# Masks as matmuls, norm, ranks, rotation and the next block's copy on GpSimd, output and router in halves, deeper tile buffers: one attention and mixture-of-experts layer on one core

## The chip, the cores and the metric

The kernel runs on one core of one Trainium2 chip. The metric is device time in microseconds (us), the median of three runs. Engines are named as in the profile: PE (TensorE matmul) and PEld (its weight loads), DVE (VectorE), ACT (ScalarE), POOL (GpSimd, called Pool below), SP (SyncE, which only issues DMAs here).

## The reference

For four sequences of 1024 tokens with 128 features, float32 throughout, the layer is

```
q, k, v = x Wq, x Wk, x Wv            # 16 heads of 8
q, k    = rope(q), rope(k)            # t*cos + rot(t)*sin
a       = softmax(causal(q k^T / sqrt(8))) v
x1      = layernorm(x + a Wo)
g       = softmax(x1 Wr); the two largest of 8, rescaled to sum 1
out     = layernorm(x1 + sum over the two: weight * relu(x1 W1[e]) W2[e])
```

The causal mask sets scores above the diagonal to minus infinity. The 4096 tokens are sorted by expert, so that only the two chosen experts are computed for each.

## The kernel before, in words

**Units and items.** One unit is four heads of one sequence. For a unit the kernel first finds each query's largest score (20 "M" items: PE computes scores, L715, adds a mask by small bf16 matmuls where the block is on the diagonal, L726, and DVE reduces, L981). Then come 20 "E" items: PE computes scores again with the maximum subtracted (L742), ACT takes the exponential (L901), Pool zeroes the upper triangle of the 12 items that are on the diagonal (L1343, an affine select on SBUF), and PE multiplies by the values (L670). M items of one unit run beside E items of the unit before it. "C", "N" copy out and normalise a finished half unit.

**One fixed order.** A planner in plain Python writes one list of steps; every engine walks through the same list in that order and takes the steps that are its own. M, E and most other PE steps write one of three PSUM slots in turn (`slot`, two banks each); PE may refill a slot when DVE or ACT has taken it (`left`). Every engine's queue is in order, so a wait holds all that stands behind it.

**Sections.** First a section with units 0 and 1 of sequence 0; then a loop of three rounds, each with units 2 and 3 of sequence b and units 0 and 1 of sequence b+1; then units 2 and 3 of the last sequence and the expert tiles. In the profiled execution the loop rounds start at about 140, 312 and 485 us, the last two units at 661 and the tiles at 714.

**What a round carries beside the units.**
- Unit 2: the next sequence's projections. "X" copies x to `vraw` (DVE, L1040); P.0 transposes it (PE, L688; ACT copies it out, L885); P.1 and P.2 are x Wq and x rotated-Wq, P.3 and P.4 the same for k (L697). DVE multiplies each from PSUM by cos or sin into `tcos`, `tsin` (L959, L961); "G" adds them on Pool (L523), cuts the high bits on DVE (L525) and subtracts on Pool (L528). "SQ" stores q (two DMAs) and k (four DMAs) to DRAM (L546, SP), q first. "SK" loads the stacked rows of one unit (ten DMAs, L556 and L558) once all six stores have landed.
- Unit 3: the first M items of the next sequence (M0.0), which need that load.
- Unit 0 (of sequence b+1): "AT", "O" (attention output projection; DVE adds x, L1003), "L" layer norm of sequence b (DVE L502 to L513 and L1012, with the squares and the power on Pool, L488 and L493), "XT", "LG" (router logits).
- Units 0 and 1: "R", 24 small DVE steps that choose two experts (L1120 on); "CT", prefix counts by matmul; "K", 16 small DVE steps that turn counts into rows (L1170 on); "S", 16 indirect scatter DMAs issued by Pool (L1357); "F", Pool waits until they have landed.

**Tiles.** After attention come 78 tiles of 128 rows, 55 for the first three sequences and 23 for the last. For tile k SP loads rows (`load_tile`, L601), PE transposes (L796), DVE copies (L1049), ACT picks W1 (L876), PE multiplies (L807), ACT applies relu (L921), PE multiplies by W2 (L822), DVE scales (L1061), Pool scatters to `y_rows` (L1378). Loads are issued 6 tiles ahead; there are 8 input buffers (`XB`) and 4 output buffers (`y`, `SB`). Beside the first tiles stands the last sequence's chain AT to S; its table of tiles ("B", "BT") makes SP issue eight DMAs (`row_tails`, L584) between two tile loads. "Z" steps sum and normalise finished sequences (L1064 on).

Of the kernel before, what the change touches and what calls it, by code (L numbers as in the profile page):

```python
# [81 lines left out]
LN_STEPS, CHOICE_STEPS, RANK_STEPS, SPLIT_STEPS, TABLE_STEPS = 6, 24, 16, 3, 25  # L82
# [3 lines left out]
LOADS_AHEAD = 6  # L86
# [49 lines left out]
def projection_plan():  # L136

    p = lambda *ms: [("P", 1, 0, m) for m in ms]
    split = lambda which, i: [("G", 1, which, i)]
    return {0: p(0), 1: p(1), 2: p(2), 4: split(0, 0), 5: p(3), 6: split(0, 1) + split(0, 2), 7: p(4),  # L140
            8: [("SQ", 1, 0, 0)] + split(1, 0), 10: split(1, 1) + split(1, 2), 11: p(5),
            12: [("SQ", 1, 0, 1), ("SK", 1, 0, 0)]}


def ending(db):

    one = lambda kind, m=0: (kind, db, 0, m)
    ln = [one("L", i) for i in range(LN_STEPS)]
# [48 lines left out]
def steps_before():  # L197

    steps = [("P", 1, 0, m) for m in range(3)] + [("G", 1, 0, i) for i in range(SPLIT_STEPS)] + [("SQ", 1, 0, 0)]
    steps += [("P", 1, 0, 3), ("P", 1, 0, 4)] + [("G", 1, 1, i) for i in range(SPLIT_STEPS)] + [("SQ", 1, 0, 1)]  # L200
# [17 lines left out]
def beside_tiles(one):  # L218
# [33 lines left out]
def build(nc, x, Wq, Wk, Wv, Wo, Wr, W1, W2, cos, sin, out):  # L252
# [11 lines left out]
    RT, RT_CNT = CHOICE_STEPS + RANK_STEPS, 17  # L264
# [11 lines left out]
    with ctx:  # L276
# [56 lines left out]
        xnext = vraw  # L333
        vaug = [sb(f"vaug{g}", [P, NT, G, 32]) for g in range(NG)]
# [3 lines left out]
        stk_at = nc.sbuf_base  # L338
# [26 lines left out]
        XB, SB = 8, 4  # L365
# [1048 lines left out]
```

## Time and profile before

| what | value |
|---|---|
| three runs | 949.78, 953.15, 961.97 us; median 953.15 |
| profiled execution | 947.57 us, span 945.5 us, mean granted clock 0.863 |
| PE / PEld | 752.8 / 444.4 us busy (80% / 47%) |
| DVE / ACT / POOL | 575.9 / 431.7 / 318.5 us busy (61% / 46% / 34%) |
| L901, exponentials | x320, 298.6 us |
| L981, maxima | x320, 352.2 us |
| L1343, masks on Pool | x192, 93.0 us |
| L1357, L1378, scatters issued by Pool | x64 and x78, 0.96 to 1.02 us each |
| chain that ended last | PE 46%, DVE 17%, issue 12%, DMA 6%, POOL 6%, SPq 5%, ACT 5% |

Busy shares are averages over stages with different limits, and matmul ends are modelled, so a busy PE is not a PE at its peak. The granted clock is the share of 2.4 GHz that TensorE was granted; its lower level of 1.2 GHz reads 0.5.

### The profile page before, as it was taken

The numbers are of one execution on the slowest core, as the hardware profiler recorded it, in microseconds if no ns is written. First come the engines' busy times: TensorE is split into PE (matmuls) and PEld (weight loads), VectorE is DVE, ScalarE is ACT, GpSimd is POOL, SyncE is SP. The second block draws the span as 40 slices with busy tenths as digits, with TensorE's granted clock in tenths as the row PEclk, the third lists the DMA queues.
The fourth block names the chain that finished last, engine by engine and source line by source line (L and its number), as shares of the span: only waits on it lengthen the run. The fifth ranks groups of instructions, "written<-read, shape, count | busy, mean of one in ns | idle before, by whom it ended". The sixth has DMA issues, their size and how long they took to land.

```text
span 945.5 us, 19150 instructions
## 1 busy us (share of the span) xinstructions
PE 752.8 (80%) x6454; PEld 444.4 (47%) x6454; DVE 575.9 (61%) x974; ACT 431.7 (46%) x537; POOL 318.5 (34%) x417
## 2 busy tenths in 40 slices
PE   5059988879878888988878799878998799698770
PEld 3034434434433443444333344434437699698770
DVE  4667775758787375977746477776753245123642
ACT  1003653736535254644433555435686356364430
POOL 7101213312217232121534212227122436655651
PEclk9555999989978798997879879778999899799885
DMA  7780000543001035210001622001201112325322
GB/s 253 211 121 2 2 2 2 165 73 80 1 2 44 6 121 104 53 41 2 30 21 46 172 54 47 1 2 49 90 21 48 40 50 78 97 69 144 92 85 85
DMA packets 50892, 61.60 MB, mean 65 GB/s; under 512 B 7568, under 2 KB 36240, under 8 KB 50800
## 3 DMA queue, kind: packets, MB, share of 16 engines
q1 hardware_dynamic: 46256, 50.99, 21.8%
q0 software_dynamic: 4544, 9.38, 2.8%
q8 instruction: 58, 0.95, 0.4%
q14 instruction: 34, 0.28, 0.1%
HBM read 33.77 MB, written 26.05 MB: 63 GB/s over the span
## 4 chain that ended last, share of the span: by engine, by line
PE 46%; DVE 17%; issue 12%; DMA 6%; POOL 6%; SPq 5%; ACT 5%; ACTq 0%; POOLq 0%; DVEq 0%
PE opsum L670 10%; DVE negm L981 8%; PE slot L742 8%; PE slot L715 6%; PE slot L807 6%; ACT probs L901 3%; PE opsum L822 3%; PE slot L822 3%; DMA k_dram<-parts 3%; SPq L556 2%; PE slot L697 2%; PE slot L726 2%; PE slot L748 2%; POOL wide_rope L523 2%; DMA early<-k_dram 1%
## 5 line engine op out<-in xcount | busy, mean ns | idle before, releaser
L901 ACT ACTIVATE probs<-slot 128x1024 f32<-128x1024 f32 (+1 forms) x320 | 298.6, 939 | 354.6 <-PE slot L742 353.1
L981 DVE TENSOR_REDUCE negm<-slot 128x2 f32<-128x1024 f32 (+2 forms) x320 | 352.2, 1115 | 113.1 <-PE slot L726 73.8
L1343 POOL TENSOR_SCALAR_AFFINE_SELECT probs<-probs 128x256 f32<-128x256 f32 (+1 forms) x192 | 93.0, 486 | 406.9 <-ACT probs L901 406.1
L670 PE MATMUL opsum<-probs,vaug 128*32 128x256 f32 (+3 forms) x2304 | 202.0, 427 | 4.2 <-POOL probs L1343 2.5
L715 PE MATMUL slot<-early,stq 62*128 62x512 f32 (+3 forms) x384 | 81.5, 456 | 45.1 <-issue 23.6
L1378 POOL DMA_INDIRECT y_rows<-xT,xins x78 | 79.1, 1015 | 86.3 <-DVE xT L1061 73.3
L742 PE MATMUL slot<-stq,early 64*128 64x512 f32 (+3 forms) x384 | 85.3, 470 | 27.4 <-DVE negm L981 18.3
L807 PE MATMUL slot<-xinT,parts 128*128 128x128 f32 x624 | 89.8, 291 | 11.4 <-DVE xinT L1049 11.2
L715 PE MATMUL slot<-stk,stq 62*128 62x512 f32 (+3 forms) x384 | 75.7, 423 | 23.0 <-DVE negm L981 15.0
L807 PEld LDWEIGHTS slot<-xinT,parts 128*128 128x128 f32 x624 | 82.4, 206 | 13.4 <-DVE xinT L1049 12.9
L742 PE MATMUL slot<-stq,stk 64*128 64x512 f32 (+3 forms) x384 | 80.1, 442 | 7.6 <-DVE tcos L959 2.6
L742 PEld LDWEIGHTS slot<-stq,early 64*128 64x128 f32 x384 | 37.1, 205 | 102.5 <-issue 63.4
L670 PEld LDWEIGHTS opsum<-probs,vaug 128*32 128x32 f32 x2304 | 48.1, 112 | 63.2 <-issue 43.8
L921 ACT ACTIVATE parts<-slot 128x512 f32<-128x512 f32 x78 | 46.5, 596 | 63.3 <-PE slot L807 63.3
L715 PEld LDWEIGHTS slot<-early,stq 62*128 62x128 f32 x384 | 41.1, 225 | 63.5 <-issue 26.9
L742 PEld LDWEIGHTS slot<-stq,stk 64*128 64x128 f32 x384 | 35.4, 196 | 70.3 <-issue 44.7
L726 PE MATMUL slot<-maskb,pickb 64*128 64x128 bf16 (+2 forms) x768 | 64.2, 251 | 0.0
L715 PEld LDWEIGHTS slot<-stk,stq 62*128 62x128 f32 x384 | 38.5, 210 | 48.8 <-DVE negm L981 19.9
L822 PE MATMUL slot<-w2s,parts 128*128 x312 | 45.3, 292 | 10.1 <-ACT parts L921 10.0
L876 ACT ACTIVATE parts<-w1s 128x512 f32 x78 | 49.1, 629 | 9.0 <-issue 3.2
L822 PEld LDWEIGHTS slot<-w2s,parts 128*128 128x128 f32 x312 | 41.3, 206 | 11.2 <-issue 11.2
L822 PE MATMUL opsum<-w2s,parts 128*128 x312 | 43.9, 286 | 1.2 <-ACT parts L921 1.2
(164 smaller groups left out, 722.0 us busy)
## 6 DMA issues: line engine op xcount, KB each, us to landing
k_dram<-parts SPq DMA_DIRECT2D x16, 512.0 KB, 5.9
stq<-q_dram SPq DMA_DIRECT2D x128, 64.0 KB, 3.5
xins<-x_rows SPq DMA_DIRECT2D x78, 65.0 KB, 1.8
q_dram<-parts SPq DMA_DIRECT2D x8, 512.0 KB, 4.4
early<-k_dram SPq DMA_DIRECT2D x16, 256.0 KB, 4.7
stk<-k_dram SPq DMA_DIRECT2D x16, 256.0 KB, 4.0
yk<-y_rows SPq DMA_DIRECT2D x8, 512.0 KB, 4.9
w1s<-in_L_ffn_W_dram SPq DMA_DIRECT2D x1, 2048.0 KB, 8.9
```

The costliest lines, as they stand in the source:

```text
L670: mm = nc.tensor.matmul(opsum[half][32 * h:32 * h + 32, 512 - w + first:512 - w + last], vaug[g][:, j, h, :], probs[k % RING][:, bank, col ...
L715: mm = nc.tensor.matmul(ps[:, bank, col:col + keys], stq[g][rows, half, j, P * (i % 4):P * (i % 4) + P].bitcast(F32R), stk[g][rows, j, 512 ...
L726: mm = nc.tensor.matmul(on[:, :, keys - P + after:keys], pickb[rows, k, :], maskb[rows, k, after:].unsqueeze(1).to_broadcast([TILE_ROWS, p ...
L742: mm = nc.tensor.matmul(ps[:, bank, col:col + w], stk[g][rows, h // 2, P * j:P * j + P].bitcast(F32R), stq[g][rows, half, h // 2, 512 - w: ...
L807: mm = nc.tensor.matmul(hid_ps[k % 2][:, P * c:P * c + P], w1e[k % SB][:, P * c:P * c + P], xinT[k % SB][:, :], start=True, stop=True, ski ...
L822: mm = nc.tensor.matmul(y_ps[k % 2], hid[k % SB][:, P * c:P * c + P], w2s[:, bass.ds(e, 1), c, :], start=(c == 0), stop=(c == FC - 1))
L876: nc.scalar.activation(w1e[k % SB], w1s[:, bass.ds(e, 1), :].rearrange("p e f -> p (e f)"), ACT.Copy).then_inc(w1_there, 1)
L901: nc.scalar.activation(probs[m % RING][:, :, 0:wide], slot[s][:, :, 0:wide], ACT.Exp, scale=SCALE).then_inc(left[s], 1)
L921: nc.scalar.activation(hid[(m - 2) % SB], hid_ps[m % 2], ACT.Relu).then_inc(hid_out, 1)
L981: nc.vector.tensor_reduce(dst, src, AX.X, ALU.max, negate=True).then_inc(left[s], 1)
L1343: nc.gpsimd.affine_select(out=v, in_=v, compare_op=ALU.is_ge, fill=0.0, base=0, pattern=pattern, channel_multiplier=-1).then_inc(masked, 1)
L1378: nc.gpsimd.indirect_dma_start(y_rows, bass.IndirectOffsetOnAxis(ap=xin[k % XB][:, D:D + 1].bitcast(U32), axis=0), y[k % SB], None).then_i ...
```

## The change

- **Mask.** The affine selects on Pool go. A diagonal E item gets four more matmuls into its slot (maskb as weights, a 64-column piece of pickb moving). PE no longer waits for Pool before L670.
- **Rotation.** In the rounds ACT copies P.1 to P.4 from PSUM to `tcos` and `tsin`, and Pool multiplies them by cos and sin before it adds. k is now made and stored first, q last.
- **Layer norm.** In the rounds the subtraction, the product and the copy back to `xall` move from DVE to Pool; the two reductions stay on DVE. "O" and "LG" are two halves each.
- **Choice and ranks.** R loses two steps and is spread three to an item; "CT" moves from item 2 to item 9 of unit 1; K runs on Pool (its two reductions as three small adds each), and all of S follows it there.
- **X** moves from DVE to Pool, where it is the first step of the round, behind F of the round before.
- **Tiles.** Loads 10 ahead, 16 input buffers, 8 output buffers; the layer norm steps of the last sequence stand further apart, with the squares and the power sent to Pool earlier.

```diff
-LN_STEPS, CHOICE_STEPS, RANK_STEPS, SPLIT_STEPS, TABLE_STEPS = 6, 24, 16, 3, 25
+LN_STEPS, CHOICE_STEPS, RANK_STEPS, SPLIT_STEPS, TABLE_STEPS = 7, 22, 16, 3, 25
-LOADS_AHEAD = 6
+LOADS_AHEAD = 10
...
-    return {0: p(0), 1: p(1), 2: p(2), 4: split(0, 0), 5: p(3), 6: split(0, 1) + split(0, 2), 7: p(4),
-            8: [("SQ", 1, 0, 0)] + split(1, 0), 10: split(1, 1) + split(1, 2), 11: p(5),
-            12: [("SQ", 1, 0, 1), ("SK", 1, 0, 0)]}
+    return {0: p(0), 1: p(3), 2: p(4), 3: split(1, 0), 5: split(1, 1) + split(1, 2) + p(1), 6: p(2),
+            7: [("SQ", 1, 0, 1)] + split(0, 0), 9: split(0, 1) + split(0, 2), 10: p(5),
+            11: [("SQ", 1, 0, 0), ("SK", 1, 0, 0)]}
...
-    frame0 = {5: [one("AT")], 7: [one("O")], 8: ln[0:3], 11: ln[3:5], 13: ln[5:6], 15: [one("XT")], 16: [one("LG")],
-              17: choice[0:6], 18: choice[6:12], 19: choice[12:18]}
-    frame1 = merge({0: choice[18:24], 2: [one("CT")], NE - 1: [one("F")]},
-                   {3 + i: rank[4 * i:4 * i + 4] for i in range(4)},
-                   {6 + i: scatter[2 * i:2 * i + 2] for i in range(4)}, {10 + i: [scatter[8 + i]] for i in range(8)})
+    frame0 = {5: [one("AT")], 7: [one("O", 0)], 8: [one("O", 1), one("L", 0), one("L", 1), one("L", 2), one("LS")],
+              13: [one("L", 3), one("L", 4), one("LP"), one("L", 5), one("L", 6)], 18: [one("XT")], 19: [one("LG", 0)]}
+    frame1 = merge({0: [one("LG", 1)], 9: [one("CT")] + rank + scatter, NE - 1: [one("F")]},
+                   {1 + i: choice[3 * i:3 * i + 3] for i in range(8)})
...
-    chain = {0: [("N", 0, NG - 1, 1)], 2: [one("AT")], 4: [one("O")], 5: [one("L", 0)], 6: [one("L", 1), one("L", 2)],
-             8: [one("L", 3)], 9: [one("L", 4)], 11: [one("L", 5)], 13: [one("XT")], 15: [one("LG")], 23: [one("CT")]}
-    choice = {16 + i: [one("R", m) for m in range(max(0, 4 * i - 2), min(4 * i + 2, CHOICE_STEPS))] for i in range(7)}
+    chain = {0: [("N", 0, NG - 1, 1)], 2: [one("AT")], 4: [one("O", 0)], 5: [one("O", 1)], 6: [one("L", 0), one("L", 1)],
+             7: [one("L", 2), one("LS")], 9: [one("L", 3)], 10: [one("L", 4), one("LP")], 12: [one("L", 5)], 13: [one("L", 6)],
+             14: [one("XT")], 16: [one("LG", 0)], 17: [one("LG", 1)], 23: [one("CT")]}
+    choice = {18 + i: [one("R", m) for m in range(max(0, 5 * i - 2), min(5 * i + 3, CHOICE_STEPS))] for i in range(5)}
...
-        XB, SB = 8, 4
+        XB, SB, YB = 16, 4, 8
...
+        xins = over("xins", [P, XB, DW], vaug_at)
...
+                eng.wait_ge(ln_pow, b + 1)
+                eng.wait_ge(x1_free, b + 1)
+                settled()
+                v.tensor_tensor(x1[0][:, :, 0:D], res, bc(stat[:, 3, :]), ALU.mult).then_inc(x1_done, 1)
             else:
-                dve.wait_ge(ln_pow, k + 1)
+                eng.wait_ge(x1_done, b + 1)
+                settled()
+                v.tensor_copy(xall[:, tokens(b), :], x1[0][:, :, 0:D]).then_inc(x1_kept, 1)
...
+        def fold(eng, v, settled, b, m, out_, in_, scratch, op):
+
+
+            if isinstance(b, int):
+                return v.tensor_reduce(out_, in_, AX.X, op)
+            four, two = scratch[:, :, 0:4], scratch[:, :, 4:6]
+            v.tensor_tensor(four, in_[:, :, 0:4], in_[:, :, 4:8], op).then_inc(folded, 1)
+            eng.wait_ge(folded, 2 * (FOLDS * b + m) + 1)
+            settled()
+            v.tensor_tensor(two, four[:, :, 0:2], four[:, :, 2:4], op).then_inc(folded, 1)
+            eng.wait_ge(folded, 2 * (FOLDS * b + m) + 2)
+            settled()
+            return v.tensor_tensor(out_, two[:, :, 0], two[:, :, 1], op)
...
-                    sp.wait_ge(y_stored[k % SB], 16 * ((k - XB) // SB + 1))
+                    sp.wait_ge(y_stored[(k - XB) % YB], 16 * ((k - XB) // YB + 1))
...
-                if first == 0 and DIAGONAL[PV_LAST[n]]:
-                    pe.wait_ge(masked, sum(DIAGONAL) * u + sum(DIAGONAL[:PV_LAST[n] + 1]))
...
+                                              start=col == 0, stop=not DIAGONAL[m], skip_group_check=True)
+                    if DIAGONAL[m]:
+
+                        pairs = len(heads) // 2
+                        for k in range(2):
+                            queries = slice(TILE_ROWS * k, TILE_ROWS * k + TILE_ROWS)
+                            for a in range(2):
+                                rows = slice(TILE_ROWS * a, TILE_ROWS * a + TILE_ROWS)
+                                on = ps[:, a, 0:pairs * w].rearrange("p (j q) -> p j q", j=pairs)
+                                mm = nc.tensor.matmul(on[:, :, queries], maskb[rows, k, :],
+                                                      pickb[rows, k, queries].unsqueeze(1).to_broadcast([TILE_ROWS, pairs, TILE_ROWS]),
+                                                      start=False, stop=k == 1, skip_group_check=True)
...
-                            late = part == 1 or DIAGONAL[item] and PV_PARTS[group] == 1
+                            late = part == 1
...
+                    if kind == "P" and 1 <= m < 5 and steps is not before:
+                        if m in (1, 3):
+
+                            act.wait_ge(split_chain, SPLIT_STEPS * (2 * (b + db) + (0 if m == 1 else -1)) + 1)
+                        act.wait_ge(filled[s], used + 1)
+                        nc.scalar.activation((tsin, tcos)[m % 2][:, :], flat, ACT.Copy).then_inc(left[s], 1)
...
+                    if kind == "L" and (steps is tail or m in (0, 1, 3)):
+                        layer_norm(dve, nc.vector, settled, b, m)
...
-                            taken(pool, b, steps, "P", 1, 0, 2 * g + 2)
+                            for at, (t, angle) in enumerate(((tcos, cosT), (tsin, sinT))):
+                                taken(pool, b, steps, "P", 1, 0, 2 * g + 1 + at)
+                                settled()
+                                nc.gpsimd.tensor_tensor(t[:, :], t[:, :], angle[:, :], ALU.mult).then_inc(turned, 1)
+                            pool.wait_ge(turned, 4 * b + 4 - 2 * g)
+                            settled()
+                    if kind == "X":
+
+                        pool.wait_ge(x_rest_in, 16)
+
+                        pool.wait_ge(vaug_done, NG * (b + 1))
+                        settled()
+                        nc.gpsimd.tensor_copy(xnext[:, :, :], xall[:, tokens(b + 1), :]).then_inc(xnext_done, 1)
...
+                    if kind == "L" and steps is body and m not in (0, 1, 3):
+                        layer_norm(pool, nc.gpsimd, settled, b, m)
+                    if kind == "LS":
+                        norm_squares(pool, settled, b, res, sq)
+                    if kind == "LP":
+                        norm_power(pool, settled, b)
+                    if kind == "K" and steps is body:
+                        rank(pool, nc.gpsimd, settled, b, m)
```

## Rows read from the trace of the kernel before

**Rows 1.** Windows by stage: us, PE, PEld, DVE, ACT, POOL busy (count), clock, DMA, GB/s.

```profile
71.60:140.00 68.40, 62.92 (x585) 28.86 (x589) 54.37 (x68) 36.05 (x41) 10.81 (x22) 0.85 0.01 2
...
365.60:464.00 98.40, 85.92 (x767) 41.11 (x767) 74.57 (x127) 47.53 (x54) 21.72 (x36) 0.85 0.16 33
...
714.00:945.50 231.50, 173.21 (x1396) 168.40 (x1395) 87.89 (x261) 100.78 (x165) 115.44 (x105) 0.87 0.28 80
```

**Rows 2.** Windows, exponentials of L901 alone: us, ACT busy (count), clock, DMA, GB/s.

```profile
108.90:138.90 30.00, 18.68 (x20) 1.00 0.01 2
365.60:464.00 98.40, 42.27 (x45) 0.85 0.16 33
```

**Rows 3.** Chain in order of time, 336 to 370 us: start, length, what.

```profile
345.06 2.37 POOL parts L528
...
350.53 5.84 DMA k_dram<-parts
...
360.73 4.83 DMA early<-k_dram
```

**Rows 4.** Timeline of PE, 360 to 368 us: start, length, instruction, idle before it.

```profile
365.61 0.69 PE L715 MATMUL slot<-early,stq 62*128 62x128 f32 x4 [4.28 <-DMA early<-k_dram]
```

**Rows 5.** Timeline of PE at the hand-over, 460 to 492 us.

```profile
464.05 0.64 PE L742 MATMUL slot<-stq,early 64*128 64x512 f32 x2
...
485.54 0.69 PE L715 MATMUL slot<-stk,stq 62*128 62x128 f32 x4 [2.85 <-issue]
...
487.04 1.97 PE L688 MATMUL slot<-ident,vraw 128*128 128x128 f32 x8
```

**Rows 6.** Timeline of POOL, 455 to 500 us: first and last of 16 scatters.

```profile
459.25 1.08 POOL L1357 DMA_INDIRECT x_rows<-x,xr  x1 [5.29 <-DVE xr L1191]
...
479.59 0.97 POOL L1357 DMA_INDIRECT x_rows<-wide_rope,xr  x1 [0.18 <-issue]
```

**Rows 7.** Groups by shape, whole span: count, busy us, mean ns, idle before.

```profile
L523 POOL TENSOR_TENSOR wide_rope<-tcos,tsin 128x1024 f32<-128x1024 f32 x6 | 14.2, 2370 | 5.8 <-DVE tsin L961 5.8
...
L959 DVE TENSOR_TENSOR tcos<-slot,cosT 128x1024 f32<-128x1024 f32 x8 | 9.8, 1224 | 17.9 <-POOL wide_rope L523 9.0 <-PE slot L697 8.9
...
L885 ACT ACTIVATE xT<-slot 128x1024 f32<-128x1024 f32 x4 | 4.1, 1024 | 6.8 <-PE slot L688 6.8
...
L1300 POOL MEMSET vaug<- 128x1024 f32 x4 | 3.6, 953 | 0.0
...
L1293 POOL TENSOR_SCALAR first_rows<-tile_no 128x8 f32<-128x8 f32 x2 | 0.4, 196 | 0.2
```

**Rows 8.** Source L1177, one small step of K on DVE: ns min/median/max, starts.

```profile
L1177 DVE TENSOR_TENSOR run<-run,before_it x32: 154/166/634, 274.9 to 785.0; 128x8 f32<-128x8 f32 x32
```

**Rows 9.** Timeline of PE, 131.5 to 134.5 us: an M item without mask.

```profile
132.48 0.40 PE L715 MATMUL slot<-stk,stq 62*128 62x512 f32 x2
132.81 0.64 PE L670 MATMUL opsum<-probs,vaug 128*32 128x256 f32 x8
```

**Rows 10.** Timeline of PE, 136 to 137.5 us: an M item with mask.

```profile
136.45 0.39 PE L715 MATMUL slot<-stk,stq 62*128 62x512 f32 x2
...
136.88 0.53 PE L670 MATMUL opsum<-probs,vaug 128*32 128x192 f32 x8
```

**Rows 11.** Costliest groups of the page: the mask matmuls of the M items.

```profile
L726 PE MATMUL slot<-maskb,pickb 64*128 64x128 bf16 (+2 forms) x768 | 64.2, 251 | 0.0
```

**Rows 12.** Waits, whole span: engine, line, releaser; us in total, times, longest.

```profile
DVE stat L510 <- POOL wide_rope L488: 3.7, 1, 3.7
...
DVE x L1012 <- POOL stat L493: 3.5, 1, 3.5
```

**Rows 13.** Timeline of SP, 808 to 821 us.

```profile
810.43 8.47 SPq L584 DMA_DIRECT2D x_rows<-blank  x8
```

**Rows 14.** Timeline of PE, 806 to 826 us: the first work after the gap.

```profile
822.09 0.48 PE L796 MATMUL slot<-ident,xins 128*128 128x128 f32 x1 [8.52 <-DMA xins<-x_rows]
```

**Rows 15.** Timeline of PE, 860 to 886 us: tiles beside the first Z steps.

```profile
871.23 2.08 PE L807 MATMUL slot<-xinT,parts 128*128 128x128 f32 x8 [3.27 <-DVE xinT L1049]
```

More of the change, by code:

```diff
@@ L424, in build @@
         rt_exp = sem("rt_exp")
+        folded = sem("folded")
+        turned = sem("turned")
         scattered = sem("scattered")
@@ L436, in build @@
         y_out = sem("y_out")
-        y_stored = [sem(f"y_stored{i}") for i in range(SB)]
+        y_stored = [sem(f"y_stored{i}") for i in range(YB)]
         yk_in = [sem(f"yk_in{b}") for b in range(B)]
@@ new lines, in rank @@
+        def rank(eng, v, settled, b, m):
+            cut, ex, g, cand, tmp = (x[:, :, :] for x in rt)
+            if m == 0:
+                taken(eng, b, steps_with(b), "CT", 0, 0, 0)
+            eng.wait_ge(rt_chain, RT * b + CHOICE_STEPS + m)
+            settled()
+            if m < NT:
+                ins = v.tensor_tensor(run[:, m + 1, :], run[:, m, :], before_it[:, 1, m, :], ALU.add)
+            elif m == 8:
+                ins = v.tensor_tensor(g, before_it[:, 0], run[:, 0:NT, :], ALU.add)
+            elif m == 9:
+                ins = v.tensor_copy(run[:, 0, :], run[:, NT, :])
+            elif m == 10:
+                ins = v.tensor_tensor(cand, g, over_tiles(first_rows[:, int(isinstance(b, int)), :]), ALU.add)
+            elif m == 11:
+                ins = v.tensor_tensor(ex, cand, cut, ALU.mult)
+            elif m == 12:
+                ins = v.tensor_tensor(g, cand, tmp, ALU.mult)
+            elif m in (13, 14):
+                ins = fold(eng, v, settled, b, m - 13, row_f[:, m - 13, :], ex if m == 13 else g, cand, ALU.add)
+            else:
+                ins = v.tensor_copy(xr[:, :, :], row_f[:, :, :])
+            ins.then_inc(rt_chain, 1)
@@ L517, in split_step @@
         def split_step(eng, ops, bb, which, m):
-            if m or which or not isinstance(bb, int):
-                eng.wait_ge(split_chain, SPLIT_STEPS * (2 * bb + which) + m)
+            if m or not which or not isinstance(bb, int):
+                eng.wait_ge(split_chain, SPLIT_STEPS * (2 * bb + 1 - which) + m)
             if m == 0:
@@ L605, in load_sums @@
                 tiles = ALL_TILES if b == B - 1 else GROUP_TILES[0]
-                for i in range(SB):
-                    sp.wait_ge(y_stored[i], 16 * len(range(i, tiles, SB)))
+                for i in range(YB):
+                    sp.wait_ge(y_stored[i], 16 * len(range(i, tiles, YB)))
                 for k in range(2):
@@ L757, in fill @@
                 elif kind == "LG":
-                    taken(pe, b, steps, "XT", 0, 0, 0)
-                    pe.wait_ge(wr_in, 16)
-                    for t in range(NT):
+                    if m == 0:
+                        taken(pe, b, steps, "XT", 0, 0, 0)
+                        pe.wait_ge(wr_in, 16)
+                    for t in range(4 * m, 4 * m + 4):
                         mm = nc.tensor.matmul(ps[:, 0, E * t:E * t + E], attnT[:, P * t:P * t + P], wr[:, :],
@@ L770, in fill @@
                 elif kind == "O":
-                    taken(pe, b, steps, "AT", 0, 0, 0)
-                    for t in range(NT):
+                    if m == 0:
+                        taken(pe, b, steps, "AT", 0, 0, 0)
+                    for t in range(4 * m, 4 * m + 4):
                         mm = nc.tensor.matmul(at(t), attnT[:, P * t:P * t + P], wo[:, :], start=True, stop=True,
@@ L951, in section @@
                     flat = ps[:, :, :].rearrange("p a c -> p (a c)")
-                    if kind == "P" and 1 <= m < 5:
+                    if kind == "P" and 1 <= m < 5 and steps is before:
                         dve.wait_ge(filled[s], used + 1)
-                        if m in (1, 3) and not (steps is before and m == 1):
-                            which = (m - 3) // 2
-                            dve.wait_ge(split_chain, SPLIT_STEPS * (2 * (b + db) + which) + 1)
+                        if m in (1, 3) and not (steps is before and m == 3):
+                            dve.wait_ge(split_chain, SPLIT_STEPS * (2 * (b + db) + (0 if m == 1 else -1)) + 1)
                         if m % 2:
@@ L961, in section @@
                             nc.vector.tensor_tensor(tsin[:, :], flat, sinT[:, :], ALU.mult).then_inc(left[s], 1)
-                    if kind == "SQ" and steps is before and m == 1:
+                    if kind == "SQ" and steps is before and m == 0:
                         for unit in range(1, NG):
```

230 lines of the change are left out of this document (88 added, 142 removed).

## The prediction, made before the change was run

> **What bounds the kernel now.** I read the windows by stage first, then the chain of waits in each stage, then timelines at the places where PE is idle. There are three regimes.
>
> Where units run without anything beside them PE is the bound: it is busy 62.92 of 68.40 us [rows 1], and 20 items take 30.0 us at a granted clock of 1.00 [rows 2]. In a round the same work is slowed. From the end of the stack load to item 9 of unit 1, 45 items take 98.4 us, where the undisturbed pace would need 45 x 1.5 = 67.5, and the clock falls to 0.85 [rows 2]. The 31 us over are what norm, choice and ranks cost: the work of DVE in the same queue as the maxima (74.57 us busy there [rows 1]), some 7 us of matmuls of their own, and the slower clock.
>
> Second, unit 2 to unit 3 is one serial chain: projections, rotation, stores, stack load, M0.0. The last subtraction starts at 345.06, the stores land at 356.37, the stack at 365.56 [rows 3], and PE stands 4.28 us for it [rows 4].
>
> Third, the tiles, 231.5 us [rows 1]. PE waits there through DVE, once for the squares on Pool and once for the power, 3.7 and 3.5 us [rows 12]; while SP issues the eight DMAs of the table, 8.47 us [rows 13], loads stop and PE is idle 8.52 us [rows 14].
>
> **The change, step by step.** The terms are set against the profiled execution, 947.6 us, of which 945.5 is the span.
>
> *Masks, 192 items.* On Pool they cost PE little, since PE was given other work. On PE the nearest row is the M item's mask. A 512-column M item without mask lets the next matmul start after 132.81 - 132.48 = 0.33 us, one with mask after 136.88 - 136.45 = 0.43 [rows 9, 10]: 0.10 us. An E mask has 64 + 64 columns per pair of heads against 128 + 64 there, but four of twelve items have two pairs; I take 0.11 us, 1.3 us a unit. The first two units and the last two are bound by PE, so they pay most of it: +2 and +1.5. In a round, 24 of the 48 fall into the 98.4 us, 2.6 us; most others lie under a wait named below. The bounds are 0 and 64.2 / 192 = 0.33 us, if the busy time of the M masks [rows 11] were their price.
>
> *Rotation and store order.* DVE loses four products of 1.22 us a round and ACT gains four copies of 1.02, as for xT; Pool gains four products, 2.37 each as its sum [rows 7]. Pool does cos product, sin product, sum and subtraction for k, then for q: 8 x 2.37 = 19 us, with DVE's cut between. The second pair starts right behind the first, so Pool ends at about the time it does now or 3 us before. Behind it stand two stores and not four (the k stores, twice the bytes, are already out), 3 us less than the 345.06 + 2.37 to 356.37 that they take now. At most the 4.28 us wait goes, with the slow restart behind it; after that PE's own arrival is the bound. I take -3.5 a round; bounds -5 and +2 (no overlap: 9.5 us of products for 4.9, less the 3 us). Two new waits could stop more. ACT's copy of P.1 waits for Pool's k sum with exponentials queued behind it, but by order the sum ends before P.1 is filled. DVE's cut waits for Pool's sum with maxima behind it, as now.
>
> *Norm, choice, ranks in the 98.4 us.* DVE loses two operations of 1.2 us, a copy of 0.7, K at 16 x 0.2 (0.17 the median of one [rows 8], a little more for the wide ones) and two R steps: 7.5 us. PE is freed of waits on masks too, about 1 us. Against that stand the 2.6 us of masks. DVE and PE share the bound here, so I take -6 a round; bounds -11 (the clock comes back as well) and +2 (DVE was not the limit). Pool's norm, two steps of 2.37 and three shorter ones, ends before XT, which now stands at item 18.
>
> A rule speaks against moving work to Pool. One small DVE addition lasted 0.63 us where 0.17 is usual [rows 8], while a mask ran on Pool. The Trainium skill (GPSIMD Engine Reference, Specifications) says that Pool shares its SBUF interfaces with VectorE and contends with VectorE instructions that have two SBUF inputs. Pool's masks, 48 x 0.49 = 23 us a round, go, and about as much comes in, but in pieces of 2.4 us. If each of the twelve splits of maxima a round met such a piece one time in six and waited half of it, that is 12 x 1.2 / 6 = 2.4 us a round, +7 in all. I take 0, since Pool's busy time a round hardly changes, and keep the 7 for the range.
>
> *The hand-over between rounds.* This is what the change pays. Now S starts at 459.25, and X, on DVE, waits for none of it. After it, Pool does CT's ranks, S, F and then X in order, and P.0 on PE waits for X with the whole of unit 2 queued behind. Item 9 of unit 1 is filled at 464.05 [rows 5]; CT and its copy put K's start at 465.5. K is 20 dependent Pool steps: 0.20 us for a small one [rows 7] plus as much for the wait between them, 8 us. S takes 479.59 - 459.25 = 20.3 us from first to last start now [rows 6], with four masks in it; without them 15 spaces of about 1.27, 19.1 in all, and 1 us to start: the last starts at 493.6. For the landing of the last and Pool's branch back I take 2.9 us, as long as PE's own branch [rows 5]: 496.5. X itself is a 1024-wide copy, between the 0.95 us of a memset and the 2.37 of a sum [rows 7]; I take 1.3. So P.0 starts near 498, now 487.04 [rows 5]: +11. PE's own branch, 2.85 us, lies under it. It happens twice (the first round has no S before it, the third hands over to the last units, which have no X): +22. Bounds 8 and 16 each: K steps at 0.25 or 0.6 us.
>
> *Tiles.* Squares and power go to Pool a tile earlier and DVE asks for them one or two tiles later: both waits of [rows 12] go, and the slow restart after the first, -8. With ten loads ahead PE has tiles enough for the eight DMAs of the table; the 8.52 us gap goes, and the slow tile behind it (0.48 us for a transpose there [rows 14]): -10.5. What is late next is Pool: an S and a y scatter for each tile take it longer than PE needs, so it falls behind over 16 tiles; eight output buffers hold what four did not. The first sums are asked for earlier, so part of the 3.27 us wait [rows 15] goes: -2.5. Together -21; bounds -28 and -10.
>
> **Sum**: 947.6 + 2 + 1.5 - 3 x 3.5 - 3 x 6 + 22 - 21 = 923.6 us. The median of the runs before lies 5.6 above their profiled execution; I put the median after 2.4 above its sum, **926 us**.
>
> **The rivals.**
> 1. *Masks cost their busy time* (slower). Place: the slot of each diagonal E item on PE. Price 0.33 us x 192 = 64 us, of which 15 are in my sum: 926 + 49 = 975. For it: PE is busy 92% in plain units. Against it: starts, not busy times, tell the spacing, and those say 0.10. It decides from about 0.35 us an item. The Trainium skill (Trainium Kernel Development and Optimization, Performance Expectations) calls matmul busy time a bad metric, as matmuls are pipelined; by it this rival falls.
> 2. *Pool's chain at the hand-over is longer*: each K step 0.8 us. 8 us more, twice: 942. For it: no row shows a dependent pair of small steps on Pool. Against it: the 0.20 us row.
> 3. *The buffers do not do what they say*: SP is held at the table or the last scatters anyhow, and the gap of [rows 14] stays: 937.
> 4. *The hand-over is hidden*: K and S end sooner than PE gets through unit 1 and the branch. 926 - 22 = 904. Against it: the 16 scatters alone are nearly as long as the 23 us from 464.05 to 487.04.
>
> **How the numbers follow.** Forecast 0.50 (its own range 908 to 938), rival 1 0.08, rival 2 0.17, rival 3 0.12, rival 4 0.13. Low: rival 4 with better rounds, 896. High: rival 2 with little gain in the tiles, 958; rival 1 is left out. A measurement of this kernel tells about 2% from no change, 934 and 972 against 953.15. Faster: most of the forecast and rival 4, a little of 2 and 3, 0.62; slower: rival 1 and the worst of 2, 0.11; the rest 0.27.
>
> **What would show it.** In the profile after: a wait of PE at L688 for Pool's copy of 9 to 14 us in the second and third round and none in the first; no wait at L715 for the stack load; four extra L726-like matmuls a diagonal E item with E to next start longer by 0.1; the 98.4 us stretch near 92; no gap of 8 us near tile 41; the tiles 21 us shorter. The prediction is wrong if P.0 does not wait, or if the plain units grow by more than 2 us each.

## The result and the profile after

The changed kernel takes **899.42 us** (median of four runs, 898.43 to 900.61) against 951.64 us for the kernel before in the same comparison (949.78 to 961.97): a ratio of 0.9431, 95% interval 0.9361 to 0.9501. The forecast was 926. The sign was right, the gain was nearly twice as large (52 us for 27), and most of the surplus came in one stretch, the norm, choice and ranks of the rounds. Of the four runs of experiment 9 below one was slow, the profiled one at 919.84 us, and its median and ratio there are those of the other three.

The head of the page after: busy time by engine, then the granted clock in 40 slices, then the chain that ended last.

```profile
span 897.7 us, 20239 instructions
PE 726.9 (81%) x7222; PEld 446.8 (50%) x7222; DVE 549.2 (61%) x899; ACT 444.5 (50%) x549; POOL 286.6 (32%) x312
...
PEclk9556899899999699999977999999999999998885
...
PE 51%; issue 13%; POOL 11%; DVE 10%; ACT 7%; SPq 3%; DMA 3%; POOLq 1%; ACTq 0%; DVEq 0%
```

DVE, 17% of the chain before, is down to 10%, and POOL, 6% before, is up to 11%, which fits a hand-over that now runs through Pool. The mean granted clock rose from 0.863 to 0.903.

The windows that answer to [rows 1], from M0.0 to item 9 of unit 1 in the second round, and the tiles (us, PE, PEld, DVE, ACT, POOL busy, clock, DMA, GB/s):

```profile
359.20:443.50 84.30, 76.95 (x867) 40.45 (x865) 67.33 (x106) 48.47 (x55) 8.95 (x7) 0.98 0.14 29
682.90:897.70 214.80, 167.57 (x1404) 163.08 (x1396) 90.75 (x261) 101.31 (x167) 114.36 (x104) 0.90 0.30 86
```

The stretch of 98.40 us became 84.30. DVE's busy time fell by 7.2 us in it, near the 7.5 that the prediction counted, but the stretch fell by 14.1. PE did a hundred matmuls more in it, and was still busy for 9.0 us less (85.92, then 76.95), at a clock of 0.98 in place of 0.85; its idle time fell by 5.1 (12.5, then 7.4).

To put every microsecond in its place I took the starts of the 320 exponentials in both traces as landmarks ("2.0" is item 0 of unit 2). The two traces differ by 47.8 us, less than the medians, because the profiled execution of the kernel before (947.57 us) was quicker than its four runs. Differences after minus before, us:

| stretch | round 1 | round 2 | round 3 | in all | forecast |
|---|---|---|---|---|---|
| start to the end of the first two units | | | | +0.5 | +2 |
| 2.0 to 3.4 (projections, rotation, stores, stack) | -4.7 | | | | -3.5 a round |
| the same with the hand-over in it | | +5.8 | +4.2 | | |
| 3.4 to 0.0 | +0.9 | +0.3 | -2.1 | -0.8 | |
| 0.0 to 1.0 (norm) | -5.0 | -6.1 | -6.2 | -17.3 | |
| 1.0 to 1.9 (choice, ranks) | -5.6 | -5.8 | -6.2 | -17.7 | |
| the three stretches from 3.4 to 1.9 together | | | | -35.8 | -18 |
| 1.9 to the end of the round | -0.9 | 0.0 | -0.9 | -1.8 | 0 |
| last two units | | | | +1.8 | +1.5 |
| tiles | | | | -17.8 | -21 |

In rounds 2 and 3 the stores and the hand-over lie in one stretch. There item 3.0 to 3.4 alone fell from 10.5 and 11.3 us to 4.4 each, while 2.0 to 3.0 grew by 11.8 and 11.1.

The hand-over is what was forecast. PE at the start of the second and the third round, and Pool before the second; these answer to [rows 5, 6]:

```profile
297.21 0.69 PE L821 MATMUL slot<-stk,stq 62*128 62x128 f32 x4 [2.97 <-issue]
...
310.37 1.94 PE L794 MATMUL slot<-ident,vraw 128*128 128x128 f32 x8 [11.45 <-POOL vraw L1357]
...
477.23 1.94 PE L794 MATMUL slot<-ident,vraw 128*128 128x128 f32 x8 [10.72 <-POOL vraw L1357]
```

```profile
277.72 0.20 POOL L608 TENSOR_TENSOR run<-run,before_it 128x8 f32<-128x8 f32 x1 [25.57 <-DVE before_it L1141]
278.10 0.20 POOL L608 TENSOR_TENSOR run<-run,before_it 128x8 f32<-128x8 f32 x1 [0.18 <-POOL run L608]
...
286.83 1.24 POOL L1381 DMA_INDIRECT x_rows<-x,xr  x1 [1.09 <-issue]
...
306.07 0.96 POOL L1381 DMA_INDIRECT x_rows<-wide_rope,xr  x1 [0.30 <-issue]
309.19 1.04 POOL L1357 COPY vraw<-xall 128x1024 f32 x1 [2.16 <-DMA x_rows<-wide_rope,xr]
```

P.0 waits for Pool's copy 11.45 us in the second round and 10.72 in the third. A dependent small Pool step is 0.20 us and 0.18 of wait, as estimated; a scatter with its space is 1.28 (15 of them from 286.83 to 306.07); the copy 1.04. M0.0, which waited 4.28 us for the stack in [rows 4], starts without a wait:

```profile
359.18 0.42 PE L821 MATMUL slot<-early,stq 62*128 62x128 f32 x4
```

### The profile page after: what moved, and what is told of

The parts are those of the page before. It is cut to its first block, busy times and chain, and to the rows that moved or that the text cites. A ratio compares the mean times of both kernels' runs of the same rounds, so it can differ in the third digit from the quotient of the medians.

```text
span 897.7 us, 20239 instructions
## 1 busy us (share of the span) xinstructions
PE 726.9 (81%) x7222; PEld 446.8 (50%) x7222; DVE 549.2 (61%) x899; ACT 444.5 (50%) x549; POOL 286.6 (32%) x312
## 4 chain that ended last, share of the span: by engine, by line
PE 51%; issue 13%; POOL 11%; DVE 10%; ACT 7%; SPq 3%; DMA 3%; POOLq 1%; ACTq 0%; DVEq 0%
PE opsum L776 14%; PE slot L848 10%; PE slot L821 8%; DVE negm L1105 6%; ACT probs L1026 5%; POOL x_rows L1381 4%; PE slot L926 4%; POOL y_rows L1402 3%; PE opsum L941 2%; PE slot L941 2%; PE slot L832 2%; PE slot L803 2%; PE slot L865 2%; SPq L664 1%; PE slot L859 1%
## 5 line engine op out<-in xcount | busy, mean ns | idle before, releaser
L776 PE MATMUL opsum<-probs,vaug 128*32 128x256 f32 (+3 forms) x2304 | 186.0, 408 | 3.5 <-ACT probs L1026 3.4
L821 PE MATMUL slot<-early,stq 62*128 62x512 f32 (+3 forms) x384 | 78.7, 440 | 33.0 <-issue 26.7
L848 PE MATMUL slot<-stq,early 64*128 64x512 f32 (+3 forms) x384 | 79.8, 440 | 20.9 <-DVE negm L1105 9.3
L926 PE MATMUL slot<-xinT,parts 128*128 128x128 f32 x624 | 87.1, 285 | 7.3 <-DVE xinT L1153 7.1
L926 PEld LDWEIGHTS slot<-xinT,parts 128*128 128x128 f32 x624 | 79.4, 199 | 9.3 <-DVE xinT L1153 8.7
L821 PEld LDWEIGHTS slot<-early,stq 62*128 62x128 f32 x384 | 37.0, 204 | 48.3 <-issue 28.3
L832 PE MATMUL slot<-maskb,pickb 64*128 64x128 bf16 (+2 forms) x768 | 59.3, 235 | 0.0
L1345 POOL TENSOR_TENSOR tcos<-tcos,cosT 128x1024 f32<-128x1024 f32 x6 | 14.1, 2348 | 136.4 <-ACT tcos L1010 136.4
L510 POOL TENSOR_TENSOR rest<-rest,stat 128x1024 f32<-128x1024 f32 x3 | 5.7, 1898 | 147.7 <-DVE stat L506 147.7
L859 PE MATMUL slot<-pickb,maskb 64*128 64x64 bf16 (+1 forms) x768 | 48.7, 206 | 0.0
```

Source lines behind the costliest of these rows:

```text
L776: mm = nc.tensor.matmul(opsum[half][32 * h:32 * h + 32, 512 - w + first:512 - w + last], vaug[g][:, j, h, :], probs[k % RING][:, bank, col ...
L821: mm = nc.tensor.matmul(ps[:, bank, col:col + keys], stq[g][rows, half, j, P * (i % 4):P * (i % 4) + P].bitcast(F32R), stk[g][rows, j, 512 ...
L832: mm = nc.tensor.matmul(on[:, :, keys - P + after:keys], pickb[rows, k, :], maskb[rows, k, after:].unsqueeze(1).to_broadcast([TILE_ROWS, p ...
L848: mm = nc.tensor.matmul(ps[:, bank, col:col + w], stk[g][rows, h // 2, P * j:P * j + P].bitcast(F32R), stq[g][rows, half, h // 2, 512 - w: ...
L859: mm = nc.tensor.matmul(on[:, :, queries], maskb[rows, k, :], pickb[rows, k, queries].unsqueeze(1).to_broadcast([TILE_ROWS, pairs, TILE_RO ...
L926: mm = nc.tensor.matmul(hid_ps[k % 2][:, P * c:P * c + P], w1e[k % SB][:, P * c:P * c + P], xinT[k % SB][:, :], start=True, stop=True, ski ...
```

## The experiments

The experiments set three theories against each other. T1 is the prediction's price: work moved off DVE is worth its own time. T2 says that beside the maxima it is worth about twice its time, since PE then stands, and runs on at a lower clock. T3 says that the masks' way over Pool was itself dear, so that moving them is a gain. Each run has its own runs of the kernel before beside it (medians 952.5 to 953.5), which the ratios refer to; differences to the kernel after set medians of different comparisons side by side.

**1. Only the masks moved**, on the kernel before.

```diff
-                if first == 0 and DIAGONAL[PV_LAST[n]]:
-                    pe.wait_ge(masked, sum(DIAGONAL) * u + sum(DIAGONAL[:PV_LAST[n] + 1]))
...
+                    if DIAGONAL[m]:
...
+                                mm = nc.tensor.matmul(on[:, :, queries], maskb[rows, k, :],
...
-                        nc.gpsimd.affine_select(out=v, in_=v, compare_op=ALU.is_ge, fill=0.0, base=0,
```

> The kernel before with one part of the change: the masks of the E items as matmuls, none on Pool. Theory 1 (what moved off DVE is worth its own DVE time, and masks are a small cost): 1.3 us more in each of the four plain units and about 2.6 in the long stretch of each round, less some 8 us of waits for Pool: 0 to +8 us, 948 to 956 profiled. Theory 3 (the masks' way over Pool, its delay and its meeting of DVE, was what slowed the rounds): 15 us or more faster, 933 or less.

Measured: 936.04 us, ratio 0.9826 (0.9778 to 0.9875). Moving the masks alone is a gain of 17 us by the medians, 1.25 to 2.2% by the interval, where the prediction charged some 11 for them. In the first round 3.0 to 3.4 fell from 11.9 to 9.3, in the second 10.5 to 8.1, in the third 11.3 to 8.6, and 1.0 to 1.9 fell by 1.1, 5.6 and 2.7. T1's sign is wrong and T3's is right, but T3's bound (933 or less) was missed: the profiled execution took 938.06. Against the trace before, 3.4 to 0.0 grew by 5.5 in three rounds and the tiles by 5.0; why is open.

**2. The E masks left out of the kernel after** (the output lacks them; M masks stay).

```diff
-                    if DIAGONAL[m]:
+                    if False:
```

> The changed kernel with the mask matmuls of the E items left out, so scores above the diagonal are not masked. It prices the masks where they are now. By the spacing of starts (0.11 us an item, part of it under other waits): 10 to 20 us faster than 899, about 885. By the busy time of such matmuls (0.33 us an item): 50 us or more faster.

Measured: 902.65 us, ratio 0.9482: not faster than with them (899.42). In the kernel after they are, in its costliest groups,

```profile
L859 PE MATMUL slot<-pickb,maskb 64*128 64x64 bf16 (+1 forms) x768 | 48.7, 206 | 0.0
```

48.7 us of busy time, and leaving them out gave nothing, where 10 to 20 us were expected. Where the clock is 1.00 with and without them, they do have a price. This is the first 3.4 to 0.0 of the kernel after, then of this one, with 32 mask matmuls less (8 items):

```profile
192.93:220.21 27.28, 26.11 (x307) 12.95 (x307) 23.96 (x31) 15.61 (x19) 0.00 (x0) 1.00 0.19 41
```

```profile
190.22:217.08 26.86, 25.33 (x275) 12.24 (x275) 23.89 (x31) 15.58 (x18) 0.00 (x0) 1.00 0.21 47
```

That is 0.4 us, about 0.05 an item; the prediction took 0.11. From 1.0 to 1.9, where both kernels do the same but for 20 mask matmuls, this is the first window of the kernel after and then of this one:

```profile
258.31:277.00 18.69, 15.85 (x160) 8.08 (x160) 14.75 (x38) 9.54 (x12) 0.00 (x0) 0.91 0.01 3
```

```profile
254.56:276.30 21.74, 19.58 (x140) 9.58 (x140) 14.94 (x38) 9.59 (x13) 0.00 (x0) 0.66 0.01 3
```

Fewer matmuls take 3 us longer, at a clock of 0.66 in place of 0.91. So the mask matmuls cost little where they stand, and over the whole kernel nothing, since with them the clock stayed up in this stretch; why it did is not shown.

**3. The masks on PE, and Pool still runs its selects** for nobody.

```diff
+                        v = w1s[:, 0, :].rearrange("p (a j q) -> p a j q", a=2, j=2)
...
-                        nc.gpsimd.affine_select(out=v, in_=v, compare_op=ALU.is_ge, fill=0.0, base=0,
+                        nc.gpsimd.affine_select(out=v, in_=v, compare_op=ALU.is_ge, fill=0.0, base=P,
```

With `base=P` the select keeps every element, so `w1s` stays as it is.

> The kernel before with the E masks as matmuls on PE, and Pool still runs its 192 affine_selects at the old places, over a tile that they leave as it is and that nobody waits for (Pool's own order apart). The same without the selects took 936 us, the kernel before 953. If the masks cost by keeping Pool busy (rotation, scatters and power behind them, DVE beside them), the selects cost the same here: 946 to 954, and P.0 to M0.0 stays long. If they cost because PE had to wait for them, nothing of that is left: 934 to 940.

Measured: 943.75 us over ten runs (938.32 to 951.91), ratio 0.9917 (0.9875 to 0.9959), between the two answers, and not to be told from no change at 2%. It is about half the gain of experiment 1, which suggests that some of the cost was the wait of PE and some the presence of the selects on Pool. Item 3.0 to 3.4 stays short with the selects there (7.8, 6.9, 6.4 us), so that part was PE's wait. How the rest divides into Pool's time and contention with DVE is open; the spread of these runs is too wide to say more.

**4. The ranks of the rounds back on DVE**, in the kernel after.

```diff
-                    if kind == "K" and steps is tail:
+                    if kind == "K":
```

> The changed kernel with the 20 rank steps K of the rounds back on DVE at the same place. Theory 1: 3.5 us of DVE time more in each round's long stretch, and about 4.5 us less at each of the two hand-overs, since DVE is quicker than Pool's 8 us: about +1, 900. Theory 2 (small dependent steps in DVE's queue cost the round twice their own time, through stalls and the lower clock): +20 - 9, about 910.

Measured: 908.98 us, ratio 0.9536 (0.9493 to 0.9578): the number of T2, but not by T2's sum. From 1.9 to the end of the round takes 30.2, 28.6 and 26.2 us in place of 21.9, 22.4 and 18.5, 22 in all; against it the second and third unit 2 fall by 5.8 and 7.2, where P.0 waits less for Pool. The waits of PE in this kernel between 275 and 320 us, over the end of the first round (us in total, times, longest):

```profile
PE slot L821 <- DVE negm L1105: 6.2, 1, 6.2
PE slot L794 <- POOL vraw L1357: 3.4, 1, 3.4
```

PE stands 6.2 us in one piece for a maximum behind the ranks. DVE at that place, from the first rank step to the next maximum, and then four of the same additions in the kernel before:

```profile
276.69 2.36 DVE L608 TENSOR_TENSOR run<-run,before_it 128x8 f32<-128x8 f32 x8 [0.24 <-DVE before_it L1141]
...
283.04 1.22 DVE L1105 TENSOR_REDUCE negm<-slot 128x2 f32<-128x1024 f32 x1
```

```profile
274.87 0.76 DVE L1177 TENSOR_TENSOR run<-run,before_it 128x8 f32<-128x8 f32 x4
```

The ranks hold DVE's queue for 6.35 us a round, where the expectation took 3.5: a step takes 0.3 us here and took 0.19 in the kernel before. The code differs in one thing, a semaphore increment (`settled`) that now stands ahead of each step, and that no run takes out alone. So 19 us of queue in three rounds cost 22 where they stand, 1.2 for one, which is nearer T1 than T2.

**5. The layer norm back on DVE**, in the kernel after.

```diff
-              13: [one("L", 3), one("L", 4), one("LP"), one("L", 5), one("L", 6)], 18: [one("XT")], 19: [one("LG", 0)]}
+              13: [one("L", 3), one("L", 4), one("LP")], 15: [one("L", 5), one("L", 6)], 18: [one("XT")], 19: [one("LG", 0)]}
...
-                    if kind == "L" and (steps is tail or m in (0, 1, 3)):
+                    if kind == "L":
...
```

> The kernel after with the layer norm's subtraction, product and copy of the three rounds back on DVE (product and copy two items later than now); squares and power stay on Pool. If a moved DVE operation is worth its own time: 1.2 + 1.2 + 0.7 = 3.1 us a round, 907 to 910. If what made DVE's work dear was the small dependent steps, these three, long and alone, hide between maxima: 898 to 903. If Pool's place for them was the slower one: below 898.

Measured: 925.25 us, ratio 0.9715 (0.9672 to 0.9758). This missed every expectation: 3.1 us of DVE a round cost 26 in three rounds, 21.0 by the profiled spans (918.7 and 897.7). From 0.0 to 1.0 the rounds are longer by 5.5, 5.5 and 6.3 us, 17.3 in all, as much as the change had gained in that stretch (17.3). DVE and PE of this kernel in the first round, where the subtraction now stands ahead of the maxima:

```profile
238.95 1.22 DVE L510 TENSOR_TENSOR rest<-rest,stat 128x1024 f32<-128x1024 f32 x1
240.09 2.35 DVE L1105 TENSOR_REDUCE negm<-slot 128x2 f32<-128x1024 f32 x2
```

```profile
241.37 0.49 PE L848 MATMUL slot<-stq,early 64*128 64x512 f32 x2 [2.79 <-DVE negm L1105]
```

The granted clock over 235 to 246 us is 0.85 here, and 1.00 in the same window of the kernel after:

```profile
235.00:246.00 11.00, 8.16 (x54) 3.79 (x58) 8.23 (x12) 4.24 (x5) 2.23 (x2) 0.85 0.01 1
```

```profile
235.00:246.00 11.00, 9.53 (x88) 4.47 (x86) 9.51 (x12) 6.48 (x7) 4.13 (x3) 1.00 0.01 1
```

**6 and 7. Work added to DVE that nobody needs**, in the kernel after, at the first items of unit 0: 16 small dependent additions, or 3 wide sums. `ghost` is a tile that nothing else reads.

```diff
+    frame0 = merge(frame0, {1 + i: [one("Q", j) for j in range(4 * i, 4 * i + 4)] for i in range(4)})
...
+                        nc.vector.tensor_tensor(ghost[:, (m + 1) % 2, :], ghost[:, m % 2, :], ghost[:, 2, :], ALU.add).then_inc(ghosts, 1)
```

```diff
+    frame0 = merge(frame0, {1 + i: [one("Q", j) for j in range(1 * i, 1 * i + 1)] for i in range(3)})
...
+                        nc.vector.tensor_reduce(ghost[:, m, :], cosT[:, :].rearrange("p (t d) -> p t d", t=NT), AX.X, ALU.add).then_inc(ghosts, 1)
```

> The kernel after (899 us) with 16 more small DVE additions a round (128x8, each on the result of the one before, as the ranks were), four an item at items 1 to 4 of unit 0; nothing waits for them but DVE itself. At 0.17 to 0.20 us they are 3 us a round. If DVE work between the maxima is worth its own time: 907 to 910. If it costs about twice that, in PE stalls and a lower clock behind them: 914 to 922. If it fits beside PE's work: 898 to 903.

> The kernel after with three more independent DVE sums a round (128x1024 of a constant into 128x8, 1.22 us each, 3.7 us a round), one an item at items 1 to 3 of unit 0, where nothing else is beside the maxima. Own time: 909 to 912. Twice that: 917 to 923, with PE standing for maxima there and a granted clock below 1 behind it. If it is the small dependent steps and not DVE's time that cost, this one stays at 899 to 904 while the other grows.

Measured: 926.92 us, ratio 0.9732 (0.9698 to 0.9766), and 921.26 us, ratio 0.9682 (0.9636 to 0.9728). What one of them is on DVE, small and then wide:

```profile
222.25 1.09 DVE L1151 TENSOR_TENSOR ghost<-ghost 128x8 f32<-128x8 f32 x4
```

```profile
220.00 1.20 DVE L1151 TENSOR_REDUCE ghost<-cosT 128x8 f32<-128x1024 f32 x1
```

Four dependent additions take 1.09 us, 0.27 each where one alone shows 0.17 [rows 8]; each has a semaphore increment ahead of it, as the ranks of experiment 4 have. So the small ones are 4.4 us of DVE a round, 13.1 in three, and cost 27.5; the wide ones 3.6 a round, 10.8 in three, and cost 21.8. The price is 2.1 and 2.0 us for one, whether the work is small and dependent or wide and alone. The wide run lies in the range that T2 expected, the small one 5 us above it.

Only about half of that price is paid where the work stands. In the wide run 0.0 to 0.14 grows by 2.9, 2.9 and 2.8 us: over 219.5 to 258 us PE's waits for maxima rise from 2.1 to 3.4 us, and the clock from 0.0 to 0.14 falls from 1.00 to 0.94. The rest comes later. Behind it unit 1 runs the same 160 matmuls in every round, here in the first, second and third:

```profile
260.55:278.75 18.20, 15.85 (x160) 8.04 (x160) 14.82 (x38) 9.53 (x13) 0.00 (x0) 0.90 0.01 3
433.60:455.77 22.17, 21.88 (x160) 11.21 (x160) 15.19 (x38) 9.59 (x13) 0.00 (x0) 0.59 0.01 2
608.42:631.00 22.58, 20.70 (x160) 10.53 (x160) 15.03 (x38) 9.59 (x13) 0.00 (x0) 0.65 0.01 2
```

No work was added there, and none waits for the sums; the kernel after takes 18.6 at a clock of 0.91. The first round loses nothing, the other two 3.6 and 4.0 us, at a lower clock. Sums of three rounds, against the kernel after, us:

| run | DVE time added | cost by the medians | 0.0 to 1.0 | 1.0 to 1.9 |
|---|---|---|---|---|
| small additions (6) | 13.1 | 27.5 | +11.1 | +10.2 |
| wide sums (7) | 10.8 | 21.8 | +12.2 | +7.1 |
| norm on DVE (5) | 9.3 | 25.8 | +17.3 | +0.2 |
| masks left out (2) | none | 3.2 | -0.3 | +7.1 |
| rotation on DVE (8) | none here, 14.6 in unit 2 | 1.1 | +7.4 | +5.1 |
| copy on DVE (10) | none here, 2.2 before unit 2 | -9.5 | +1.9 | +5.7 |

The last three rows add nothing to DVE in these two stretches, and lose 5 to 7 us from 1.0 to 1.9 too. So T2's number holds for experiments 6 and 7, but its second half, the lower clock later, is not shown to be the doing of the added work: other changes move the clock of 1.0 to 1.9 as much.

**8. The rotation products back on DVE**, in the kernel after.

```diff
-                    if kind == "P" and 1 <= m < 5 and steps is before:
+                    if kind == "P" and 1 <= m < 5:
```

> The kernel after with the four rotation products of a round back on DVE (straight from the projections, as before; ACT does not copy these), store order and all else as after. The prediction gave moving them and the order 3.5 us a round together and 7.5 us of DVE's other work 6; measured were 4.9 from P.0 to M0.0, of which the masks alone gave 2.6. Four products of 1.2 us are 4.9 us of DVE a round. Own time of DVE, outside the serial chain: 902 to 907. Twice its time: 920 to 930. If Pool's serial products are what is late at P.0 to M0.0 (9.5 us for 4.9): 890 to 898.

Measured: 900.56 us, ratio 0.9459 (0.9438 to 0.9481), the same as after; no expectation fits well. From 2.0 to 3.0 it is 3.6, 3.0 and 2.7 us shorter, since Pool's 9.5 us of products are no longer in the serial chain; from 0.0 to 1.9 it is longer by 2.1, 6.0 and 4.4, the clock from 1.0 to 1.9 being 0.91, 0.59 and 0.75, though no work differs in that stretch. So the move of the rotation, ACT's copies and Pool's products, neither gains nor loses in the whole. What P.0 to M0.0 gained came from masks that PE no longer waits for and, by what is left over, from the store order, which no run tried alone.

**9. The old number of buffers**, in the kernel after.

```diff
-LOADS_AHEAD = 10
+LOADS_AHEAD = 6
-        XB, SB, YB = 16, 4, 8
+        XB, SB, YB = 8, 4, 4
```

> The kernel after with the old number of buffers (8 input, 4 output, 6 loads ahead). The prediction gave the buffers 10.5 us (gap at the table) of its 21 for the tiles, the rest to squares and power on Pool and to the first sums: by it 908 to 912, with a PE gap of about 8 us at the table back. If scatters and not loads set the tiles' pace, 899 to 903; if all of the measured 17.8 comes from buffers, 915 to 918.

Measured: 910.28 us (905.14 to 912.50), ratio 0.954 (0.9487 to 0.9593), as expected: the buffers are worth about 11 us. The gap of [rows 14] is back:

```profile
786.75 0.48 PE L915 MATMUL slot<-ident,xins 128*128 128x128 f32 x1 [8.46 <-DMA xins<-x_rows]
```

**10 to 12. The next unit's input copied on DVE**, then also counts, ranks and scatters earlier.

```diff
-                        nc.gpsimd.tensor_copy(xnext[:, :, :], xall[:, tokens(b + 1), :]).then_inc(xnext_done, 1)
...
+                        nc.vector.tensor_copy(xnext[:, :, :], xall[:, tokens(b + 1), :]).then_inc(xnext_done, 1)
```

Experiment 10 (`x_dve`) is this alone; the copy takes 0.7 to 0.85 us on DVE. Experiment 11 (`x_early`) has it, five choice steps an item, and counts, ranks and scatters at item 6 of unit 1 in place of 9. Experiment 12 (`x_four`) has it, four choice steps an item, and the rest at item 7.

> The changed kernel with the copy X of the rounds back on DVE, so that P.0 no longer stands behind the scatters. If the hand-over costs what the trace shows, PE's 11 us wait at P.0 goes twice; Pool is still busy with the scatters when the first projections are copied out, so 3 to 4 us of each come back in the rotation: 14 to 22 us faster than 899, 877 to 885. If the wait is only put off to the stack load, no gain: 897 to 900.

> The kernel after with the x copy on DVE (890 us by itself), and the choice in five steps an item in place of three, counts and Pool's ranks and scatters at item 6 of unit 1 in place of 9. In the run with x on DVE unit 2 of the second and third round still took 48.5 us against 45.1 in the first, because Pool starts the rotation only when the scatters are out. If that is all that is left, the two units come down by 3 each: 882 to 886. If five small dependent steps between two maxima cost DVE's queue more than three, unit 1 grows by 1 to 3 us a round: 888 to 896.

> Between the two runs with x copied on DVE (three choice steps an item and ranks at item 9: 890; five and item 6: 883): four an item, counts, ranks and scatters at item 7. Five an item made unit 1 longer by 2 to 3 us a round and the next unit 2 shorter by 1 to 3. If the length of unit 1 grows with the number of small steps an item, 880 to 884; if the hand-over is what counts, 885 to 888.

Measured: 889.96 us (ratio 0.9328, 0.9283 to 0.9373), 882.98 (0.9268, 0.9216 to 0.9319) and **882.30 (0.9289, 0.9263 to 0.9314)**: all beat both kernels. The last two are not told apart. The first lies between its two answers (877 to 885, or 897 to 900), so the two waits of 11 us were worth 9.5, not 22; the other two lie in a range that was given. P.0 no longer waits; this is its start in the first of them, and in the third, PE's own branch before it:

```profile
298.36 1.97 PE L794 MATMUL slot<-ident,vraw 128*128 128x128 f32 x8
```

```profile
296.70 0.69 PE L821 MATMUL slot<-stk,stq 62*128 62x128 f32 x4 [3.00 <-issue]
...
298.33 1.97 PE L794 MATMUL slot<-ident,vraw 128*128 128x128 f32 x8
```

The second and third unit 2 take 48.7 and 48.2 us with the copy alone, 48.0 and 45.2, and 45.3 and 45.3, against 44.1 to 45.1 in first rounds. So the rest of the hand-over goes when the scatters start earlier, as it would if Pool's rotation waited for them. Against that, 1.0 to 1.9 takes 20.3 us in each round of the third run, 18.6 in the kernel after.

## Why the prediction came out too small

**The step that failed** is "Norm, choice, ranks in the 98.4 us": "DVE and PE share the bound here, so I take -6 a round". It was -35.8 us in three rounds, not -18. The work that left DVE was counted rightly: 7.5 us a round by the prediction, 7.2 by the windows. What the step put at nothing is the clock. Its bound of -11 had named it, "the clock comes back as well", and I took the value without it. In the windows of the second round PE's busy time fell by 9.0 us with a hundred matmuls more, at 0.98 for 0.85, and its idle time by 5.1. The idle time alone is about the -6 that I took; the rest, nearly two thirds of the 14.1, is matmuls run quicker (their ends are modelled in the profile).

What brought the gain and the clock is shown for one half only. From 0.0 to 1.0 (-17.3) experiment 5 puts the norm back on DVE, and the whole gain goes; the clock from 0.0 to 0.14 is then 0.94, 0.94 and 0.89 in place of 1.00. Even there experiment 8 loses 7.4 with no work put back. From 1.0 to 1.9 (-17.7) the cause stays open: no run puts choice and ranks back where they stood, experiment 1 has -9.4 there with the masks alone, and the clock of this stretch moves by as much in runs that leave its work as it is.

The second part of that step is the 2.6 us of masks set against the gain. Experiment 2 shows about 0.05 us an item where the clock is 1.00, half of what I took, and nothing net; experiment 1 shows that taking the selects off Pool gains. The plain units grew by 0.5 and 1.8 where +2 and +1.5 were forecast. So rival 1 is out: 0.10 us an item was, if anything, too much. (Its price was wrong in one place: the sum holds some 11 us of masks, not 15.)

**Rotation and store order**: -4.7 in the first round for -3.5, near enough in size, for reasons other than given. About 2.6 of it is PE's wait for masks (experiment 1). The products on Pool lose about 3 us in this chain, and what they bring back comes later, at a higher clock, for a reason that is not shown (experiment 8). M0.0 has no wait for the stack any more, as forecast.

**The hand-over**: 22 forecast, and P.0 waits 11.45 and 10.72; by landmarks about +19, if the -4.7 of the first round is taken to hold in the stretches of the other two (5.8 + 4.7 and 4.2 + 4.7). Its links were right one by one: 0.38 us a rank step, 8 us of ranks, 19.2 us from the first scatter to the last, a copy of 1.04 for 1.3. Rival 2 fell to the 0.20 + 0.18 us rows, rival 4 to the wait itself.

**Tiles**: -17.8 for -21. The buffers gave about 11 us (experiment 9) for 10.5, so rival 3 is out. Both waits of [rows 12] are gone from the trace. The first sums did not help: the change does not ask for them earlier, since their place in the plan is the same in both kernels, and the wait of [rows 15] is still there.

```profile
818.92 2.08 PE L926 MATMUL slot<-xinT,parts 128*128 128x128 f32 x8 [3.15 <-DVE xinT L1153]
```

With these terms in place of mine the sum closes, as it must when the stretches cover the whole span: 945.5 + 0.5 + 1.8 - 4.7 + 5.8 + 4.2 - 35.8 - 1.8 - 17.8 = 897.7, which is the span.

The contention that the prediction kept 7 us for does not show as a loss: DVE in the stretch lost about as much busy time as work was moved (7.2 for 7.5).

## What to carry to other kernels

Where PE and another engine alternate in one pipeline, do not price what leaves that engine's queue at its own time alone. Look whether PE then stands for it, and what clock the same matmuls get in this stretch and the next. Here the price of work between the maxima was 1.2 for one (the ranks, where they stand) to 2.8 (the norm), and the clock had a large part in it; so a term for it belongs in the sum, with a range of its own. Do not price extra matmuls by their busy time: 48.7 us of them cost nothing net here. And where a helper engine works in order, the one step that the next stage waits for belongs ahead of the slow stores or on another engine: under 0.9 us on DVE took away two waits of 11, and was worth 9.5 us in all.

## What the runs showed that I had not expected

The clock is set by more than the stretch itself: the same 160 matmuls from 1.0 to 1.9 took 18.6 us at 0.91, and 20.7 at 0.75 (third round of the first run with the copy on DVE) or 22.2 at 0.59 (its second round), while the work of the stretch itself is identical. In that run the first round took 18.6 at 0.91. Taking matmuls away (experiment 2) made the stretch slower. In the kernel before the clock of that stretch was 0.65, 0.65 and 0.72; this is its first round:

```profile
266.57:290.88 24.31, 19.67 (x144) 7.95 (x142) 17.39 (x45) 9.34 (x11) 7.04 (x10) 0.65 0.04 11
```
